# GNN block: 16-bit node keys in PSUM, step innermost, for VectorE's comparisons; node names loaded to all partitions by DMA

### What is the reference?

```python
h = relu(layernorm(x))
msg = concat([h[dst], h[src] - h[dst]]) @ W0.T + b0
agg = segment_max(msg, dst)             # 0 where a node has no edges
x = x + relu(agg)
h = relu(layernorm(x))
agg = segment_sum(edge_attr, dst)
y = relu(concat([h, agg, u]) @ W1 + b1)
x = x + relu(y @ W2 + b2) @ W3 + b3
```

### Which lines change?

The constants that VectorE compares with now lie in PSUM as bf16 instead of f32, repeated so that the step is the innermost index, and are written there once, through f32 words. `oh_lo` and `oh_hi` take the same order, so that TensorE reads them with a stride of 4 and of 8 elements. The names of a loop come twice by DMA, broadcast to all 128 partitions: as f32 for ScalarE, in two buffers, and as 16-bit keys (name plus 8192, its bits read as bf16) for VectorE, which copies the keys to PSUM once a loop. TensorE's spreading of the names and ScalarE's copy of them fall away.

```diff
 # buffers
-        oh_lo = sb("oh_lo", [P, SLOTS, CHUNK, P], BF16)
-        oh_hi = sb("oh_hi", [P, SLOTS, CHUNK, NT], BF16)
+        QUAD = CHUNK // 2
+        oh_lo = sb("oh_lo", [P, SLOTS, 2, P, QUAD], BF16)
+        oh_hi = sb("oh_hi", [P, SLOTS, NT, CHUNK], BF16)
...
-        names_row = sb("names_row", [1, EPICK])
-        names_sb = w0_both[:, 0:EPICK]
+        names_more = sb("names_more", [P, EPICK])
+        names = [names_more[:], w0_both[:, 0:EPICK]]
+        keys_sb = fix[:, 0:EPICK // 2]
...
-        iota_f = pO[:, 3 * P:4 * P]
+        KEYS = EPICK // 2
+        key_words = [pT[:, q, 0:KEYS] for q in range(2)]
+        keys = [w.bitcast(BF16) for w in key_words]
+        low_words = pT[:, 0, KEYS:KEYS + P * QUAD // 2]
+        high_words = pT[:, 1, KEYS:KEYS + NT * CHUNK // 2]
+        low_of = low_words.bitcast(BF16).rearrange("p (n k) -> p n k", k=QUAD)
+        high_of = high_words.bitcast(BF16).rearrange("p (n k) -> p n k", k=CHUNK)
...
-        names = [pT[:, q, 0:EPICK] for q in range(2)]
 # SyncE
+            def of_loop(table, i):
+                return table[(i + 1) * SLOTS - ON_PE:(i + 1) * SLOTS, :].rearrange(
+                    "(a r) e -> a (r e)", a=1).to_broadcast([P, EPICK])
+
             def load_names(i):
+
+                if i == FIRST + 1:
+                    for h in range(2):
+                        sp.wait_ge(a_taken[h], NG)
+                elif i > FIRST + 1:
+                    sp.wait_ge(oh_far, (i - FIRST - 1) * (NT // PERIOD))
+                sp.dma_start(names[i % 2], of_loop(pe_names, i)).then_inc(names_in, 16)
+
+            def load_keys(i):
+
                 if i > FIRST:
-                    sp.wait_ge(names_ready, i - FIRST)
-                sp.dma_start(names_row[:], pe_names[(i + 1) * SLOTS - ON_PE:(i + 1) * SLOTS, :]
-                             .rearrange("(a r) e -> a (r e)", a=1)).then_inc(names_in, 16)
+                    sp.wait_ge(keys_taken, i - FIRST)
+                sp.dma_start(keys_sb.bitcast(BF16), of_loop(pe_keys, i)).then_inc(keys_in, 16)
...
-                if i + FIRST + 1 < LOOPS:
-                    load_names(i + FIRST + 1)
+                    if s == 1 and FIRST < i + 2 < LOOPS:
+                        load_names(i + 2)
+                        load_keys(i + 2)
 # ScalarE
-                    ins = act.activation(oh_act[r][:, k, :], names_sb, ACT.Abs, bias=node_neg[:, t:t + 1])
+                    ins = act.activation(oh_act[r][:, k, :], names[q], ACT.Abs, bias=node_neg[:, t:t + 1])
...
-                act.wait_ge(names_ready, i - FIRST + 1)
-                act.activation(names_sb, names[q], ACT.Copy).then_inc(names_taken, 1)
-                act.wait_ge(names_taken, i - FIRST + 1)
+                act.wait_ge(names_in, (i - FIRST) * 16 + 16)
 # TensorE
-                    mm = pe.matmul(pH[:, 0:NT], oh_lo[:, s, j, :], oh_hi[:, s, j, :], start=False, stop=False,
+                    mm = pe.matmul(pH[:, 0:NT], oh_lo[:, s, j // QUAD, :, j % QUAD], oh_hi[:, s, :, j], start=False, stop=False,
                                    skip_group_check=True)
...
-            def broadcast_names(i, q):
-                pe.wait_ge(names_in, (i - FIRST) * 16 + 16)
-                pe.matmul(names[q], ones[0:1, :], names_row[:], start=True, stop=True).then_inc(names_ready, 1)
-
-            broadcast_names(FIRST, 0)
...
-                    if t == 5 * PERIOD and not (isinstance(i, int) and i == LOOPS - 1):
-                        broadcast_names(i + 1, 1 - q)
 # VectorE, prologue
-            dve.wait_ge(w0_turned, 1)
-            dve.tensor_copy(iota_f, iota_i[:]).then_inc(dve_own, 1)
+            dve.tensor_copy(oh_lo[:, SLOTS - 1, 0], iota_i[:].rearrange("p (n a) -> p n a", a=1).to_broadcast(
+                [P, P, QUAD])).then_inc(dve_own, 1)
+            dve.tensor_copy(oh_hi[:, SLOTS - 1], iota_i[:, 0:NT].rearrange("p (n a) -> p n a", a=1).to_broadcast(
+                [P, NT, CHUNK])).then_inc(dve_own, 1)
...
+            for h in range(2):
+                dve.wait_ge(hT_ready[h], NG)
+            dve.tensor_copy(low_words, oh_lo[:, SLOTS - 1, 0].rearrange("p n k -> p (n k)").bitcast(F32)
+                            ).then_inc(dve_own, 1)
+            dve.tensor_copy(high_words, oh_hi[:, SLOTS - 1].rearrange("p n k -> p (n k)").bitcast(F32)
+                            ).then_inc(dve_own, 1)
+            own += 2
+            dve.wait_ge(dve_own, own)
             split_rest(0)
 # VectorE, loops
-                dve.tensor_scalar(oh_dve_at(q * (used + 1) + m), names[q], node_col[:, t:t + 1],
+                dve.tensor_scalar(oh_dve_at(q * (used + 1) + m), keys[q], node_key[:, t:t + 1],
                                   None, ALU.is_equal).then_inc(oh_dve_ready, 1)
...
-                    oh_lo[:, s, h * n:(h + 1) * n], iota_f.rearrange("p (a q) -> p a q", a=1).to_broadcast([P, n, P]),
-                    lo_b[:, bass.ds(k0, n)].rearrange("p (k a) -> p k a", a=1).to_broadcast([P, n, P]),
+                    oh_lo[:, s, h], low_of,
+                    lo_b[:, bass.ds(k0, QUAD)].rearrange("p (a k) -> p a k", a=1).to_broadcast([P, P, QUAD]),
                     ALU.is_equal).then_inc(onehots, 1)
...
-                    oh_hi[:, s], iota_f[:, 0:NT].rearrange("p (a q) -> p a q", a=1).to_broadcast([P, CHUNK, NT]),
-                    hi_b[:, bass.ds(k0, CHUNK)].rearrange("p (k a) -> p k a", a=1).to_broadcast([P, CHUNK, NT]),
+                    oh_hi[:, s], high_of,
+                    hi_b[:, bass.ds(k0, CHUNK)].rearrange("p (a k) -> p a k", a=1).to_broadcast([P, NT, CHUNK]),
                     ALU.is_equal).then_inc(onehots, 1)
...
                     if s == 0 and j == 1:
-                        dve.wait_ge(names_taken, i - FIRST + 2)
+                        dve.wait_ge(keys_in, (i - FIRST + 2) * 16)
+                        dve.tensor_copy(key_words[1 - q], keys_sb).then_inc(keys_taken, 1)
+                        dve.wait_ge(keys_taken, i - FIRST + 2)
```

More of the change, by code:

```diff
@@ L21 @@
 F32 = mybir.dt.float32
+I16 = mybir.dt.int16
 BF16 = mybir.dt.bfloat16
@@ L32 @@
 FIRST = 2
+KEY = 8192
 ON_PE = 3
@@ L96, in gnn_block @@
         pe_names = nc.dram_tensor("pe_names", (STEPS // CHUNK, P), F32, kind="Internal").ap()
+        pe_keys = nc.dram_tensor("pe_keys", (STEPS // CHUNK, P), BF16, kind="Internal").ap()
         NO_EDGES = P * STEPS
@@ L197, in gnn_block @@
         pe_srcT = spare[0:PE_TILES, PE_TILES:PE_TILES + P]
-        node_col = spare[:, PE_TILES + P:PE_TILES + P + NT]
+        node_key = spare[:, PE_TILES + P:PE_TILES + P + NT]
+        pe_keysT = spare[0:PE_TILES, PE_TILES + P + 2 * NT:PE_TILES + P + 2 * NT + P // 2].bitcast(I16)
         node_neg = spare[:, PE_TILES + P + NT:PE_TILES + P + 2 * NT]
@@ L263, in gnn_block @@
         names_in = sem("names_in")
-        names_ready = sem("names_ready")
-        names_taken = sem("names_taken")
+        keys_in = sem("keys_in")
+        keys_taken = sem("keys_taken")
         oh_far = sem("oh_far")
@@ L392, in _ @@
                     sp.dma_start(to, what).then_inc(w_in, 16)
-            sp.wait_ge(pe_src_set, 1)
+            sp.wait_ge(pe_src_set, 2)
             sp.dma_start(pe_names, pe_srcT).then_inc(pe_names_out, 16)
+            sp.dma_start(pe_keys, pe_keysT.bitcast(BF16)).then_inc(pe_names_out, 16)
             def load_attr(i, s):
@@ L421, in _ @@
                 load_attr(0, s)
-            sp.wait_ge(pe_names_out, 16)
+            sp.wait_ge(pe_names_out, 32)
             load_names(FIRST)
+            load_keys(FIRST)
             for i in range(LOOPS - 1):
@@ L612, in one_hots @@
                                ).then_inc(oh_act_ready, 1)
-            act.wait_ge(node_ready, 2)
+            act.wait_ge(node_ready, 1)
             act.wait_ge(parts_ready, NG)
             for i, q in pe_loops(act):
-                act.wait_ge(names_ready, i - FIRST + 1)
-                act.activation(names_sb, names[q], ACT.Copy).then_inc(names_taken, 1)
-                act.wait_ge(names_taken, i - FIRST + 1)
+                act.wait_ge(names_in, (i - FIRST) * 16 + 16)
                 for p in range(NT // PERIOD):
@@ L740, in _ @@
             pe.wait_ge(w_in, 16 * 10)
-            pe.wait_ge(pe_src_set, 1)
+            pe.wait_ge(pe_src_set, 2)
             pe.matmul(pO[:, 256:257], w1[:, 2, :], u_col[:], start=True, stop=True).then_inc(u_ready, 1)
@@ L952, in _ @@
             take_B(NG - 1)
-            own = 6
+            own = 7
             dve.wait_ge(src_in, 48)
@@ L958, in _ @@
                             ).then_inc(pe_src_picked, 1)
-            dve.tensor_copy(node_col, node_i[:]).then_inc(node_ready, 1)
+            dve.memset(node_key, 0.0).then_inc(dve_own, 1)
+            own += 1
+            dve.wait_ge(dve_own, own)
+            dve.tensor_scalar(node_key.bitcast(I16).rearrange("p (t h) -> p t h", h=2)[:, :, 1], node_i[:], float(KEY),
+                              None, ALU.add).then_inc(dve_own, 1)
+            own += 1
```

(8 more changed lines are left out.)

### Where does the old version spend its time?

One profiled execution on the slowest core, in us unless ns is written; L12 is line 12 of the kernel. 1 busy time (PEld: TensorE's weight loads), 2 busy tenths in 40 slices (PEclk: granted clock), 3 DMA queues, 4 the chain that ended last, 5 costly groups with the idle time before them and its releaser, 6 DMA issues.

```text
span 1120.6 us, 19927 instructions
## 1 busy us (share of the span) xinstructions
PE 803.1 (72%) x5034; PEld 454.4 (41%) x5038; DVE 905.5 (81%) x2678; ACT 856.9 (76%) x1274; POOL 818.4 (73%) x835
## 2 busy tenths in 40 slices
PE   6505887787687785886867858868778688841597
PEld 6502444444343342443434425434334244420365
DVE  7599888888697896996978869969789699875474
ACT  4653988988599697896987969969879789810375
POOL 5577777777777777777777777777777777774772
PEclk9955998998899898998998989989989799975699
DMA  8619876877688676886886768768768687774353
GB/s 215 175 54 297 241 218 198 236 227 213 173 247 243 198 227 186 253 235 176 250 237 197 226 190 252 231 177 249 221 197 241 189 244 228 219 226 153 94 151 101
DMA packets 80055, 232.02 MB, mean 207 GB/s; under 512 B 19222, under 2 KB 39190, under 8 KB 66775
## 3 DMA queue, kind: packets, MB, share of 16 engines
q1 hardware_dynamic: 53047, 174.44, 49.1%
q0 software_dynamic: 26768, 56.54, 21.5%
q10 hardware_dynamic: 144, 0.13, 0.1%
HBM read 115.40 MB, written 115.65 MB: 206 GB/s over the span
## 4 chain that ended last, share of the span: by engine, by line
POOL 61%; issue 23%; DVE 7%; DMA 4%; PE 4%; ACT 0%; DVEq 0%; POOLq 0%; ACTq 0%; SPq 0%
POOL ring L500 57%; POOL ring L529 4%; DMA ring<-B_rows,src_t 2%; PE pM L722 2%; DVE ring L1116 2%; DVE edges L1029 1%; DVE oh_lo L1065 1%; DVE ring L1128 1%; DVE AB L1019 1%; PE pT L713 1%; DVE AB L1035 1%; DMA X<-x_dram 0%; ACT AB L553 0%; PE pO L873 0%; DVE oh_hi L1072 0%
## 5 line engine op out<-in xcount | busy, mean ns | idle before, releaser
L500 POOL DMA_INDIRECT ring<-B_rows,src_t x760 | 754.1, 992 | 243.0 <-issue 228.0
L790 PE MATMUL pM<-edges,AB 128*128 128x384 bf16 x2352 | 606.0, 341 | 0.0
L790 PE MATMUL pM<-edges,tiles 128*128 128x384 bf16 x1176 | 403.5, 343 | 208.9 <-DVE edges L1055 160.0
L608 ACT ACTIVATE edges<-w_both,tiles 128x384 bf16<-128x384 f32 x840 | 441.3, 601 | 109.3 <-PE pM L790 106.7
L1116 DVE SCALAR_TENSOR_TENSOR ring<-ring,drop 128x128 f32<-128x128 f32 x760 | 259.5, 341 | 97.7 <-DMA ring<-B_rows,src_t 66.6
L611 ACT ACTIVATE edges<-edges,ones 128x1920 bf16<-128x1920 bf16 x168 | 318.4, 1895 | 5.5
L790 PEld LDWEIGHTS pM<-edges,AB 128*128 128x128 bf16 x2352 | 238.8, 102 | 148.9 <-issue 28.0
L1128 DVE SCALAR_TENSOR_TENSOR ring<-ring,keep 128x128 f32<-128x128 f32 x832 | 285.2, 343 | 0.0
L790 PEld LDWEIGHTS pM<-edges,tiles 128*128 128x128 bf16 x1176 | 118.7, 101 | 357.2 <-DVE edges L1055 202.0
L1055 DVE TENSOR_SCALAR edges<-pT,tiles 128x384 bf16<-128x384 f32 x336 | 204.2, 608 | 36.3 <-issue 36.3
L1065 DVE TENSOR_TENSOR oh_lo<-pO,lo_b 128x512 bf16<-128x512 f32 x208 | 141.7, 681 | 19.1 <-PE pH L753 17.8
(11 more groups left out here) (144 smaller groups left out, 386.0 us busy)
## 6 DMA issues: line engine op xcount, KB each, us to landing
run_rows<-ring SPq DMA_DIRECT2D x103, 1024.0 KB, 5.1
ring<-edge_attr_dram SPq DMA_DIRECT2D x104, 448.0 KB
ring<-B_rows,src_t POOLq DMA_INDIRECT x760, 2.7
ring<-edge_attr_dram SPq DMA_DIRECT2D x104, 60.0 KB
X<-x_dram SPq DMA_DIRECT2D x6, 448.0 KB, 6.8
B_rows<-AB SPq DMA_DIRECT2D x6, 448.0 KB, 3.0
out_dram<-ring SPq DMA_DIRECT2D x7, 256.0 KB, 2.9
ring<-edge_attr_dram SPq DMA_DIRECT2D x73, 4.0 KB
```

The source lines that it names most:

```text
L500: pool.indirect_dma_start(gat[:, s, j, :], None, B_rows, bass.IndirectOffsetOnAxis(ap=src_t[:, k0 + j:k0 + j + 1], axis=0)).then_inc(signa ...
L608: ins = act.activation(oh_act[r][:, k, :], names_sb, ACT.Abs, bias=node_neg[:, t:t + 1])
L790: mm = pe.matmul(pGT[q], B_parts[part][:, t, :], hot, start=(t == 0 and part == 0), stop=(t == NT - 1 and part == 2))
```

### How long did it take before?

| | |
|---|---|
| time, median of 3 runs | 1120.83 us (1120.65 to 1122.8) |
| profiled execution: its time, its span | 1122.29 us, 1120.6 us |
| busy: TensorE, VectorE, ScalarE, GpSimd | 803.1, 905.5, 856.9, 818.4 us |
| chain that ended last, by engine | GpSimd 61%, issue 23%, VectorE 7%, DMA 4%, TensorE 4% |
| mean busy share of the DMA engines, 300 to 900 us | 75 to 76% |

### What happened to the run time?

The edit hardly moved the run time (+0.32%).

| | before | after |
|---|---|---|
| time, median of 22 runs each, taken side by side | 1121.83 us | 1125.42 us |
| ratio | | 1.0032, 95% interval 1.0022 to 1.0042 |
| profiled execution: its time, its span | 1122.29, 1120.6 us | 1123.46, 1121.7 us |
| busy: VectorE | 905.5 us | 777.3 us |
| busy: TensorE, ScalarE, GpSimd | 803.1, 856.9, 818.4 us | 825.0, 847.5, 821.6 us |

The kernel became slower by 0.32%, some 3.6 us, although VectorE lost 128 us of work. The two profiled executions differ by only 1.1 us of span; the trace after is the fastest of its 22 runs, so its differences understate the change.

What follows compares the result with a forecast made beforehand. GpSimd's gathers were taken to bound the kernel, so VectorE's savings fall off the path; nothing at the head and about 0.48 us at the tail sum to about -0.5 us: 1120.0 us, between 1113.5 and 1126 us.

Steps and rivals of the forecast that it cites:

- GpSimd bounds the loops, and VectorE runs behind it with slack: From 300 to 900 us: GpSimd issues 466 gathers, 1.29 us each, with only 2.1 us of waiting for VectorE.
- The comparisons fall to 0.40, 0.41 and 0.35 us, 140 us off VectorE in all: VectorE's comparisons in the loops: 5.9 us less work per loop, some 140 us over 26 loops, nearly all off the path.
- The gathers remain as many and as long: GpSimd's gathers in the loops: number and length assumed unchanged, 987 ns busy and 0.3 us of issue each.
- The strongest way to the other side: GpSimd's gathers: added broadcast transfers or VectorE's denser accesses lengthen 760 gathers by 10 ns each, 7.6 us, giving 1128 us.
- Head and tail, -0.5 us together: Loop start: VectorE's added copies and faster comparisons leave nothing; behind the last gather two comparisons give back about 0.48 us.

### Why was the prediction wrong: the gathers did not stay as long?

**The main cause.** The kernel is bound by GpSimd's 728 gathers behind the first loop, and the shorter comparisons made VectorE hold these gathers for longer. A gather takes 0.94 us alone. VectorE's steps, the running maximum and the running sum, come in pairs and each read two SBUF tensors. A gather that starts while such a step is running is, in most cases, held until that step or the next one of the pair ends, and takes up to 1.43 us: all 221 held gathers before and all 205 after ended 0.80 to 0.84 us after the end of such a step. With both steps' second tensor taken from PSUM every gather took 0.94 to 0.96 us, and the kernel before fell from 1123.93 to 1089.78 us, the kernel after to 1087.80 us. So without holds the change is 2.0 us faster; with them it is 3.6 us slower (ratio 1.0032, 1.0022 to 1.0042). From these times I estimate that the holds cost the change about 5.6 us more than they cost the kernel before; the two profiled executions show 2.9 us of it (36.7 against 33.8 us), the one after being the fastest of its 22 runs. With the whole change kept but the comparisons made long again by 4-byte operands, the ratio was 0.9991 (0.9978 to 1.0004). With the added transfers reduced to one partition it stayed at 1.0051 (1.0032 to 1.0070).

The Trainium skill, "SBUF — State Buffer", section "Who interferes with whom", says that a VectorE instruction with two SBUF inputs contends with a GpSimd instruction that reads SBUF, and one with at most one SBUF input, outside the modes that use both ports, does not. The traces agree, if the gather counts as reading SBUF by its offsets `src_t`, which lie there: gathers under such a step took 1.08 us on average before and 1.11 after, under the same step with a PSUM input 0.944 us. Its section "SBUF: two separate sides" adds that whichever of the two starts first blocks the other for the whole instruction. One half of that is seen here: where the step had begun at least 0.06 us before the gather, 188 of 195 gathers were held before and 146 of 155 after. The other half is not: VectorE's steps took 341 to 344 ns before and after the change, and 343 to 346 ns where no gather was held.

**Point by point.** The forecast was 1120.0 us, between 1113.5 and 1126; the measured 1125.42 us lies inside, near the upper end, but on the side that was given the smallest chance (slower, 0.21).

- *GpSimd bounds the loops, and VectorE runs behind it with slack*: right. After the change GpSimd waited for VectorE nowhere from 300 to 900 us, and VectorE's wait for gathered rows grew there from 24.7 to 87.2 us.
- *The comparisons fall to 0.40, 0.41 and 0.35 us, 140 us off VectorE in all*: right, 409, 416 and 351 ns; the lengths and counts of the two traces give 143 us, and VectorE's busy time fell by 128 us, with the keys' copy in it. (The forecast's own terms, with comparisons of names in 24 of the 26 loops, add up to 148 us rather than 140; nothing hangs on it.)
- *The gathers remain as many and as long*: this step failed. It was assumed from the rare waits of GpSimd for VectorE, and a hold is no wait there: it is inside the gather's own busy time. The sign stood in the row that was used: 987 ns was a mean of gathers of 0.94 us and held ones of up to 1.43 us, 34 us over the kernel. A sum of 34 us on the path that depends on when VectorE's steps fall could not be taken as fixed in a change that moves VectorE's steps.
- *The strongest way to the other side, 10 ns more for each gather by transfers or by denser accesses of VectorE, 1128 us*: it was the right place. Its first reason, the transfers, is refuted as the main cause: added to the kernel before they gave 1.0006 (0.9994 to 1.0018), and taken from the kernel after they gave nothing back. The second is near, though it is not the comparisons that hold gathers but the steps between them: with the comparisons short and the steps' second tensor in PSUM no gather was held. The size was about half: (1125.42 - 1121.83) us over 728 gathers is 5 ns each, or 7.7 ns with the 2.0 us that the rest of the change gives back.
- *Head and tail, -0.5 us together*: right in sign, too small. In the traces the second loop starts 0.73 us earlier, and from the start of the last gather to VectorE's end it takes 3.7 us instead of 4.4, some 1.5 us together; without holds the medians differ by 2.0 us.

**How shorter comparisons hold gathers longer.** Not more gathers were held (221 before, 205 after), but the holds of 0.18 us or more went from 33 to 64 and their sum from 14.5 to 23.0 us. Two things are seen. With short comparisons VectorE's pairs mostly repeat every 0.75 to 0.9 us, and two times 0.85 us are the 1.40 + 0.30 us of a held gather and its issue, so that one long hold can lead to the next. That happened 16 times after the change, 29 times with the loads to one partition, and never in the three kernels with long comparisons (before, before with the added bytes, after with 4-byte comparisons), where pairs mostly repeat every 0.95 to 1.15 us. But this chain is not most of the rise: holds of 0.35 us or more went only from 31 to 35. What is new are holds of 0.18 to 0.35 us, 29 instead of 2. In nearly all of them the gather starts 0.13 to 0.30 us into a maximum step of 0.34 us and is held through the sum step behind it; of the gathers that started there, 28 of 105 were held so after the change and none of 77 before. Why the sum step then holds the gather too is not shown, nor which share of the 5.6 us each of the two has. Nor is it settled why the holds cost more still with the transfers taken away (43.5 against 36.7 us in one trace each); the intervals of the two ratios overlap.

### What carries over to other kernels?

Where GpSimd's indirect transfers set the pace, read the spread of their durations and not only the mean: a gather that is 0.94 us at one time and 1.4 us at another was being held here, and what held it was on the critical path although its engine had slack. Look for VectorE instructions with two SBUF tensors over the start of the long ones, and price a change of VectorE's timing by them; an input taken from PSUM ended the holds here and was worth 34 us of the kernel before, over nine times what the change moved (that run left out the use of the gathered and attribute rows, so it shows the price and is no remedy yet). Making an engine faster that is not the bound gave back 2.0 us at the head and tail here, and cost more than that by changing when it disturbs the engine that is.

### What did the runs show of the hardware that was not expected?

- VectorE's step with two SBUF tensors holds a gather's issue on GpSimd until it, or the next one of the pair, is over: 0.49 us at most beyond 0.94 us, and over the kernel before 34 of 1124 us. The gather ends 0.80 to 0.84 us after the step. One SBUF and one PSUM tensor hold nothing (0.94 to 0.96 us). When gather and step start within 0.03 us, either outcome is seen.
- Without holds the runs also scattered less: five runs of the kernel before, with the steps' second tensor in PSUM, lay within 1.0 us, 22 runs as it was within 8.7 us.
- VectorE's 16-bit comparison was fast only along adjacent elements: 384 elements took 409 ns with adjacent ones and 647 ns with a stride of 4 bytes, 512 elements 416 and, with 8 bytes, 1299 ns, 392 elements 351 and, with 16 bytes, 1904 ns.
- With TensorE's reads of the one-hot matrices at strides of 8 and 16 bytes the counting matmuls went from 188 to 269 ns and their weight loads from 98 to 118 ns, off the critical path.
